# Cross-attention and a quantised feed-forward block: the query projection ahead of all keys, a GpSimd hold, ScalarE rounding

## The chip, the cores and the metric

The kernel runs on the 8 cores of one Trainium2 chip, one batch element a core; every core holds all weights. Cores do not talk to each other. The time is that of the slowest core in microseconds (us), and shorter is better. Engines are named as in the profile: PE is TensorE (matmuls), DVE is VectorE, ACT is ScalarE, POOL is GpSimd, SP is SyncE, which issues most DMAs.

## What is computed

For one core, with x of 256x256, ctx of 1601x128, 16 heads of width 128:

```python
h = layernorm(x)
q = rmsnorm((h @ Wq).reshape(256, 16, 128), gq)
k = rmsnorm((ctx @ Wk).reshape(1601, 16, 128), gk)
v = (ctx @ Wv).reshape(1601, 16, 128)
attn = softmax(einsum('qhd,khd->hqk', q, k) / sqrt(128))
x = x + einsum('hqk,khd->qhd', attn, v).reshape(256, 2048) @ Wo
# feed-forward, bitlinear: activations rounded to 8 bits, weights to -1, 0, 1 by their mean magnitude
def weight_quant(w):
    scale = 1 / clip(mean(abs(w)), 1e-5)
    return clip(round(w * scale), -1, 1) / scale
h = gelu(silu(bitlinear(layernorm(x), w1, b1)))
x = x + bitlinear(layer_norm(h) * g + b, w2, b2)
```

## The kernel before

**Precision.** Most products are made as three bf16 matmuls (upper by upper, upper by lower, lower by upper). The upper half of a float32 is read in place; the lower half is made by a subtraction on another engine (`wk_lower`, `wq_lower`, `wkT_lower`, `split_ctx` on POOL; `p_lower`, `o_lower`, `acc_lower` and others on DVE).

**Keys.** The context has NT = 13 tiles of 128 rows (the last of 65). The normalised keys are never made. A raw key projection ("k", t, g) of tile t and head group g (4 heads, 4 groups) serves only for its sums of squares. ACT squares it out of PSUM: either as four pieces of 128 columns, each summed as it goes (L479), or, for the jobs in `BY_VECTOR`, as one plain square of 512 columns into `sq` (L472) that DVE sums (L718). `k_scales` on DVE makes the inverse roots, ten tiny dependent instructions (L741, then `rsqrt`, L671 to L679); they enter as the scale of the exponential. The first group's roots are made in two parts, tiles 0 to 6 (`K_PART`) and 7 to 12.

**Queries.** ("q", t, g) projects them, ACT copies and squares them, `q_scales` on DVE makes the roots, `normalise_q` on POOL multiplies, ("turn", i) transposes on PE, ("wk", i) takes them through the key weights. `qp_lo` (L752) is the last thing a pair of heads needs before its scores.

**Steps.** There are 104 steps: 8 pairs of heads, each with 13 context tiles. I call the 13 steps of a pair a unit. In step n PE makes the scores of step n + 3 (LAG), then the jobs listed in AT[n], then the weighted sum of step n. ACT makes the exponential of a step (L535, two instructions), then the jobs of AT[n - 3]. DVE makes the lower half of the probabilities (L643) and adds them up (L779). In steps named by `f32_tiles` the weighted sum is one float32 matmul (L1191) and DVE makes no lower half. Before the steps come the jobs of BEFORE: two x tiles, two keys (`project_first`), two q, five keys, turn, two keys, wk. All queues are in order: what waits holds up everything behind it.

**POOL's order.** wq_lower(0), wkT_lower(0), normalise_q(0), half of split_ctx, wk_lower(1), normalise_q(1), the other half, and then wq_lower(1) and on, with no wait but those for their inputs. Late in the steps it rounds the feed-forward weights (`ternary`: 4 parts of three instructions, L409 to L411) once ACT has summed their magnitudes (L554) and DVE has made the means.

**SP's order.** x, Wk group 0, four tiles of the transposed context, Wq group 0, the other tiles, WkT group 0, the g vectors, ctx, and the rest. The feed-forward weights overwrite wq and are loaded after the last q projection.

Of the kernel before, what the change touches and what calls it, by code (L numbers as in the profile page):

```python
# [23 lines left out]
def xattn_ffn(nc, x, ctx, ctxT, Wq, Wk, WkT, WvT, Wo, gq, gk, w1T_in, b1, ln_g, ln_b, w2T_in, b2, out):  # L24
# [28 lines left out]
    K_FIRST = 2  # L53
    CT_TILES = 4
# [46 lines left out]
    BY_VECTOR = [j for i, j in enumerate(SQUARES) if j[0] == "k" and (i < early_k + 2 and i % 3 != 2 or i % 3 == 1)]  # L101
# [1218 lines left out]
```

## Time and profile before

| what | value |
|---|---|
| median of 2 runs | 298.53 us (297.82 to 299.25) |
| the profiled execution's own time | 297.64 us |
| its span on the slowest core | 295.8 us, granted clock 0.919 |
| spans of all cores | 294.0 to 295.8 us |
| busy: PE, DVE, ACT, POOL | 82%, 85%, 66%, 18% of the span |
| chain that ended last | PE 49%, DVE 25%, no visible cause 12%, ACT 8%, DMA 3% |

A timeline row gives start, duration, engine, line, operation, output and input with shapes, the count of merged instructions, and in brackets the idle time before it with what ended it. PE durations are modelled ends and overlap; the distance of two starts is the better price.

### The profile page before, as it was taken

The page shows a single profiled execution, that of the slowest core. Times are in us where ns is not written, and L with a number is a line of the kernel's source. Part 1 is how long each engine was busy: PE and PEld are TensorE (multiplying, and loading weights), DVE is VectorE, ACT ScalarE, POOL GpSimd, SP SyncE. Part 2 cuts the span into 40 slices and gives each one's busy share as a digit, 9 for nine tenths or more (in the row PEclk, how much of TensorE's full clock was granted, in tenths as well). Part 3 has the DMA queues.
Part 4 walks back from the last instruction along what each step waited for, and adds up shares of the span by engine and source line. Part 5 has one row for each costly group of instructions (what it writes and reads, how often), then busy time and mean ns, then how long its engine had stood idle before and what let it go on. Part 6 is the DMA issues. An engine that isn't in the chain of part 4 may idle for free.

```text
span 295.8 us, 4102 instructions; the slowest of 8 cores (294.0 to 295.8 us)
## 1 busy us (share of the span) xinstructions
PE 241.4 (82%) x1150; PEld 116.1 (39%) x1172; DVE 250.3 (85%) x523; ACT 194.3 (66%) x615; POOL 53.6 (18%) x49
## 2 busy tenths in 40 slices
PE   8494198999699999999699999999999985754105
PEld 3131044443355445444354444555554532311103
DVE  5289768768889878689998897999978999899896
ACT  2266099897757896989479968767798844216051
POOL 2217320000900000008000000300000995021010
PEclk9869589999989999999999999999999999967557
DMA  6889940000000000000000004900000000000001
GB/s 139 195 203 323 352 149 0 0 2 1 0 0 3 0 1 2 0 0 1 3 0 0 3 0 150 276 3 0 2 1 0 1 2 1 0 0 0 1 0 35
DMA packets 6180, 13.69 MB, mean 46 GB/s; under 512 B 717, under 2 KB 3214, under 8 KB 5646
## 3 DMA queue, kind: packets, MB, share of 16 engines
q1 hardware_dynamic: 6158, 13.44, 15.7%
q8 instruction: 9, 0.15, 0.2%
q14 instruction: 13, 0.11, 0.1%
HBM read 13.17 MB, written 0.26 MB: 45 GB/s over the span
## 4 chain that ended last, share of the span: by engine, by line
PE 49%; DVE 25%; issue 12%; ACT 8%; DMA 3%; POOL 1%; SPq 0%; DVEq 0%; ACTq 0%; POOLq 0%
PE bank L1033 15%; PE bank L1034 15%; PE bank L1035 14%; DVE acc L779 7%; ACT squares_out L479 4%; DMA wq_all<-in_Wq 3%; ACT p_f L535 3%; DVE p_lo L643 2%; PE bank L1119 2%; PE bank L1208 1%; DVE n2k L718 1%; PE bank L1191 1%; PE bank L1100 1%; DVE p_f L912 1%; DVE x_res L802 1%
## 5 line engine op out<-in xcount | busy, mean ns | idle before, releaser
L535 ACT ACTIVATE p_f<-bank,guard,rk 128x256 f32<-128x256 f32 (+1 forms) x208 | 106.9, 575 | 48.5 <-PE bank L1035 47.7
L643 DVE TENSOR_TENSOR p_lo<-p_f 128x512 bf16<-128x512 f32 (+1 forms) x94 | 68.7, 731 | 22.0 <-ACT p_f L535 20.7
L779 DVE TENSOR_TENSOR acc<-acc,p_f 128x512 f32<-128x512 f32 (+1 forms) x88 | 68.3, 776 | 0.8 <-ACT p_f L535 0.7
L1033 PE MATMUL bank<-qp_hi,cT_hi 128*128 128x512 bf16 (+1 forms) x102 | 39.6, 388 | 7.7 <-issue 7.6
L479 ACT ACTIVATE squares_out<-bank 128x128 bf16<-128x128 f32 x156 | 41.7, 313 | 0.6 <-PE bank L1035 0.6
L1034 PE MATMUL bank<-qp_lo,cT_hi 128*128 128x512 bf16 (+1 forms) x104 | 40.3, 387 | 0.1
L1035 PE MATMUL bank<-qp_hi,cT_lo 128*128 128x512 bf16 (+1 forms) x103 | 40.0, 388 | 0.0
L1033 PE MATMUL bank<-p_f,c_hi 128*128 128x512 bf16 (+1 forms) x87 | 34.0, 391 | 5.4 <-DVE p_lo L643 5.1
L479 ACT ACTIVATION_READ_ACCUMULATOR squares_out<-bank 128x1 f32 x156 | 36.5, 246 | 0.0
L1035 PE MATMUL bank<-p_f,c_lo 128*128 128x512 bf16 (+1 forms) x92 | 35.8, 390 | 0.2
L398 POOL TENSOR_TENSOR qf<-qf,rq 128x512 f32<-128x512 f32 x8 | 10.1, 1274 | 142.2 <-DVEq L735 142.2
L1034 PE MATMUL bank<-p_lo,c_hi 128*128 128x512 bf16 (+1 forms) x91 | 34.6, 380 | 0.4
L1033 PE MATMUL bank<-wk_f,cT_hi 128*128 128x512 bf16 x49 | 19.3, 394 | 2.0 <-ACT squares_out L479 1.0
L1034 PE MATMUL bank<-wk_lo,cT_hi 128*128 128x512 bf16 x50 | 18.9, 378 | 0.1
L1033 PEld LDWEIGHTS bank<-qp_hi,cT_hi 128*128 128x128 bf16 (+1 forms) x104 | 10.4, 100 | 21.9 <-issue 10.6
L1035 PE MATMUL bank<-wk_f,cT_lo 128*128 128x512 bf16 x47 | 18.2, 387 | 0.0
L1034 PEld LDWEIGHTS bank<-qp_lo,cT_hi 128*128 128x128 bf16 (+1 forms) x104 | 10.3, 99 | 15.7 <-issue 4.1
L1035 PEld LDWEIGHTS bank<-qp_hi,cT_lo 128*128 128x128 bf16 (+1 forms) x104 | 10.3, 99 | 13.0 <-issue 1.3
L1033 PEld LDWEIGHTS bank<-p_f,c_hi 128*128 128x128 bf16 (+1 forms) x94 | 9.2, 97 | 15.7 <-DVE p_lo L643 8.7
L718 DVE TENSOR_REDUCE n2k<-sq 128x4 f32<-128x512 f32 x21 | 13.9, 676 | 1.2 <-ACT sq L472 1.1
L802 DVE SCALAR_TENSOR_TENSOR x_res<-bank,rec,x_res 128x256 f32<-128x256 f32 x32 | 13.9, 474 | 1.0 <-PE bank L1035 0.8
L409 POOL TENSOR_SCALAR wq_all<-wq_all,w_inv 128x1024 f32<-128x1024 f32 x4 | 7.2, 1788 | 37.8 <-DVE w_inv L813 37.8
(184 smaller groups left out, 397.0 us busy)
## 6 DMA issues: line engine op xcount, KB each, us to landing
wq_all<-in_Wq SPq DMA_DIRECT2D x4, 512.0 KB, 13.0
wo_f<-in_Wo SPq DMA_DIRECT2D x1, 2048.0 KB, 17.6
wk_f<-in_Wk SPq DMA_DIRECT2D x4, 256.0 KB, 10.6
wvT<-in_WvT SPq DMA_DIRECT2D x1, 1024.0 KB, 12.2
wq_all<-in_w1T SPq DMA_DIRECT2D x1, 1024.0 KB, 6.7
wq_all<-in_w2T SPq DMA_DIRECT2D x1, 1024.0 KB, 10.5
ctx_f<-in_ctx SPq DMA_DIRECT2D x1, 768.0 KB
wkT_f<-in_WkT SPq DMA_DIRECT2D x1, 768.0 KB, 9.7
```

Of the source, the lines that this page charges most:

```text
L398: pool.tensor_tensor(q4, q4, r4, ALU.mult).then_inc(q_normed, 1)
L409: link(pool.tensor_scalar(w, w, w_inv[:, k // 2:k // 2 + 1], ROUND, ALU.mult, ALU.add))
L479: ins = act.activation(squares_out[:, n % 2, h], src[:, h], ACT.Square, accum_out=sums[:, j:j + 1])
L535: e = act.activation(p_f[0:rows, t, q], bank[0:rows, s, q], ACT.Exp, scale=rk[0:rows, g, at + j:at + j + 1], bias=guard[0:rows, 1:2])
L643: dve.tensor_tensor(dst, src, hi, ALU.subtract).then_inc(made, 1)
L718: dve.tensor_reduce(n2k[:, g, 4 * t:4 * t + 4], sq[:, m % SQ_RING, :].rearrange("p (h d) -> p h d", h=4), AX.X, ALU.add).then_inc(reduced, 1)
L779: dve.tensor_tensor(acc[0:rows, u % 2, :], a, p_f[0:rows, t, :], ALU.add).then_inc(added, 1)
L802: ins = dve.scalar_tensor_tensor(out=x_res[:, c % QT, :], in0=bank[:, bank_at(i), j * DIM:(j + 1) * DIM], scalar=rec[:, u % 2, c:c + 1], i ...
L1033: pe.matmul(dst, a_hi, b_hi, start=start, stop=False)
L1034: pe.matmul(dst, a_hi, b_lo, start=False, stop=False)
L1035: return pe.matmul(dst, a_lo, b_hi, start=False, stop=stop)
L1119: last = pe.matmul(dst[:, a * DIM:(a + 1) * DIM], wvT[:, h * C:(h + 1) * C], wo_f[:, h, :], start=True, stop=True)
```

## The change

1. BEFORE is now x, x, q, q, keys 0 to 4, turn, keys 5 and 6, wk, key 7. `project_first` goes. Keys 8 to 12 of the first group are jobs of the steps -3 to -1, which now can have jobs. K_PART is 5.
2. SP loads x, Wq group 0, five context tiles, Wk group 0, the other tiles. The four g loads are issued from ACT, ahead of its first work. Wk group 2 comes ahead of WvT and Wo.
3. DVE makes the lower halves of Wk and of the context after x's, makes the guard after q_scales, five instructions of the first key roots before the turn's lower half and the other five after it. The upper half of ctx (`c_hi`) is made after all jobs of BEFORE, in two parts.
4. POOL makes normalise_q(0), 5 tiles of split_ctx, normalise_q(1), 8 tiles, and waits for the second part of the first key roots before any lower half of group 1; later groups are held back in the same way until a group's roots are made.
5. Key jobs in the steps are all summed on ACT; only 5 keys in BEFORE are left in `BY_VECTOR` (21 before).
6. The rounding of the weights is on ACT, 4 parts of two instructions (Identity with a rounding constant as bias, then Sign), one instruction at each even step from step 80 on. The magnitudes are summed from step 70 on (83 before).
7. `f32_tiles`: one tile in unit 0, two in units 1 to 4, three in units 5 to 7: 18 in all (10 before). den and out jobs come one step later.

```diff
-    K_FIRST = 2
-    CT_TILES = 4
+    CT_TILES = 5
-    early_k = 9
-    K_PART = 7
-    BEFORE = [("x", 0, 0), ("x", 1, 0)] + [("k", t, g) for t, g in k_all[:K_FIRST]] + [("q", 0, 0), ("q", 1, 0)]
-    BEFORE += [("k", t, g) for t, g in k_all[K_FIRST:7]] + [("turn", 0, 0)]
-    BEFORE += [("k", t, g) for t, g in k_all[7:early_k]] + [("wk", 0, 0)]
+    K_PART = 5
+    early_k = 8
+    BEFORE = [("x", 0, 0), ("x", 1, 0), ("q", 0, 0), ("q", 1, 0)] + [("k", t, g) for t, g in k_all[:K_PART]]
+    BEFORE += [("turn", 0, 0)] + [("k", t, g) for t, g in k_all[K_PART:7]] + [("wk", 0, 0)] + [("k", t, g) for t, g in k_all[7:early_k]]
...
-    WEIGHTS_AT = 6 * NT + 9
+    WEIGHTS_AT = 5 * NT + 9
+    ROUND_AT = WEIGHTS_AT + LAG + 3
...
-        room = 2 if n % NT == 0 and n < 5 * NT or n in (1, 3, 8, 12, 14) else 1 if not AT[n] or AT[n][0][0] == "den" else 0
+        if n < 2:
+            return 2
+        if n in (3, 8, 14) or n % NT == 0 and n < 5 * NT:
+            return 2
+        return 1 if all(j[0] in ("den", "turn") for j in AT[n]) else 0
...
-    BY_VECTOR = [j for i, j in enumerate(SQUARES) if j[0] == "k" and (i < early_k + 2 and i % 3 != 2 or i % 3 == 1)]
+    BY_VECTOR = [j for i, j in enumerate(SQUARES) if j[0] == "k" and (i < early_k + 2 and i % 3 != 2)]
...
-        return () if u < 4 else (6,) if u == 4 else (3, 6, 9)
+        return (6,) if u == 0 else (4, 8) if u < 5 else (3, 6, 9)
@@ block.sync @@
+            load_wq(0)
+            sp.dma_start(cT_f[:, a:b], ctxT[:, a:b]).then_inc(ld_cT[0], 16)
             load_wk(0)
-            sp.dma_start(cT_f[:, a:b], ctxT[:, a:b]).then_inc(ld_cT[0], 16)
-            load_wq(0)
@@ block.gpsimd @@
             normalise_q(0)
-            split_ctx(0, NT // 2)
+            split_ctx(0, 0, K_PART)
+            normalise_q(1)
+            split_ctx(1, K_PART, NT)
+            pool.wait_ge(rk_made, 2)
             wk_lower(1)
-            normalise_q(1)
-            split_ctx(NT // 2, NT)
+            wq_lower(1)
+            wkT_lower(1)
+            wk_lower(2)
             for g in range(1, G4):
-                wq_lower(g)
-                if g + 1 < G4:
-                    wk_lower(g + 1)
-                wkT_lower(g)
                 normalise_q(2 * g)
                 normalise_q(2 * g + 1)
-            for k in range(4):
-                ternary(k)
+                if g + 1 < G4:
+                    pool.wait_ge(rk_made, g + 2)
+                    if g + 2 < G4:
+                        wk_lower(g + 2)
+                    wq_lower(g + 1)
+                    wkT_lower(g + 1)
@@ block.scalar @@
+            def ternary():
+                act.wait_ge(w_inverted, 1)
+                act.wait_ge(consts, 4)
+                for k in range(4):
+                    w = (w1_f, w2_f)[k // 2][:, k % 2 * F:(k % 2 + 1) * F]
+                    act.activation(w, w, ACT.Identity, scale=w_inv[:, k // 2:k // 2 + 1], bias=round_up[:, 0:1]).then_inc(w_rounded, 1)
+                    yield
+                    act.wait_ge(w_rounded, k + 1)
+                    act.activation(wT[:, k * F:(k + 1) * F], w, ACT.Sign, bias=round_down[:, 0:1]).then_inc(w_ternary, 1)
+                    yield
...
-            cT_upper(0)
+            act.dma_start(g_cols[:, 0:1], gq.rearrange("(d a) -> d a", a=1)).then_inc(ld["g"], 16)
+            act.dma_start(g_cols[:, 1:2], gk.rearrange("(d a) -> d a", a=1)).then_inc(ld["g"], 16)
+            act.dma_start(g_rows[:, 0, :], gq.partition_broadcast(P)).then_inc(ld["g"], 16)
+            act.dma_start(g_rows[:, 1, :], gk.partition_broadcast(P)).then_inc(ld["g"], 16)
             for i in range(len(BEFORE)):
+                if JOBS[i] == ("q", 0, 0):
+                    cT_upper(0)
                 do_job(i)
@@ block.vector @@
-            wk_lower0()
-            cT_lower(0)
+            early = k_scales(0, K_PART, 0)
             for i in range(len(BEFORE)):
                 do_job(i)
                 if JOBS[i] == ("x", QT - 1, 0):
+                    wk_lower0()
+                    cT_lower(0)
                     cT_lower(1)
-                elif JOBS[i] == ("q", 0, 0):
-                    whole(scales_and_guard())
                 elif JOBS[i] == ("q", QT - 1, 0):
                     whole(q_scales(0))
-                    dve.wait_ge(ld["ctx"], 32)
-                    dve.tensor_copy(c_hi[:], ctx_f[:]).then_inc(c_hi_made, 1)
+                    whole(scales_and_guard())
+                elif JOBS[i] == ("k", K_PART - 1, 0):
+                    for _ in range(5):
+                        next(early)
                 elif JOBS[i] == ("turn", 0, 0):
-                    whole(k_scales(0, K_PART, 0))
+                    whole(early)
+            dve.wait_ge(ld["ctx"], 32)
+            for t0, t1 in ((0, K_PART), (K_PART, NT)):
+                dve.tensor_copy(c_hi[:, t0:t1, :], ctx_f[:, t0:t1, :]).then_inc(c_hi_made, 1)
```

## Rows read from the trace of the kernel before

**Rows 1.** The page: its head, one costly group of DVE, one DMA issue.

```profile
span 295.8 us, 4102 instructions; the slowest of 8 cores (294.0 to 295.8 us)
...
L718 DVE TENSOR_REDUCE n2k<-sq 128x4 f32<-128x512 f32 x21 | 13.9, 676 | 1.2 <-ACT sq L472 1.1
...
wq_all<-in_w2T SPq DMA_DIRECT2D x1, 1024.0 KB, 10.5
```

**Rows 2.** Windows: stretch, its length, then busy us of PE, PEld, DVE, ACT, POOL.

```profile
27.28:37.26 9.98, 2.39 (x10) 1.08 (x11) 7.86 (x13) 0.60 (x2) 5.38 (x5) 0.62 0.99 351
37.26:65.04 27.78, 26.85 (x120) 12.18 (x121) 20.32 (x42) 25.58 (x106) 1.58 (x2) 0.95 0.12 37
65.04:99.30 34.26, 31.39 (x153) 15.45 (x155) 29.73 (x59) 25.76 (x101) 7.68 (x5) 0.95 0.00 1
99.30:128.40 29.10, 28.72 (x146) 13.96 (x147) 23.04 (x43) 24.65 (x92) 0.00 (x0) 1.00 0.00 1
128.40:159.10 30.70, 27.75 (x146) 14.09 (x148) 29.13 (x56) 24.06 (x91) 6.11 (x4) 1.00 0.00 1
...
205.90:226.70 20.80, 20.68 (x105) 10.57 (x106) 18.01 (x32) 18.09 (x37) 0.00 (x0) 1.00 0.01 1
226.70:250.10 23.40, 19.15 (x94) 9.06 (x94) 22.73 (x29) 13.12 (x26) 17.98 (x12) 1.00 0.00 1
```

**Rows 3.** Timeline from 0 to 28 us: the query projection and its roots.

```profile
11.72 1.89 POOL L383 TENSOR_TENSOR wq_lo<-wq_all 128x1024 bf16<-128x1024 f32 x1 [9.21 <-DMA wq_all<-in_Wq]
13.76 0.58 PE L1033 MATMUL bank<-wq_all,xlnT_hi 128*128 128x512 bf16 x1 [4.42 <-POOL wq_lo L383]
15.87 2.16 DVE L643 TENSOR_TENSOR cT_lo<-wT,cT_hi 128x1152 bf16<-128x1152 f32 x1
20.74 0.17 DVE L733 TENSOR_SCALAR n2q<-n2q 128x8 f32<-128x8 f32 x1 [0.25 <-ACT squares_out L479]
```

**Rows 4.** Timeline from 27 to 38 us: the first key roots and the first scores.

```profile
28.58 1.80 DVE L672 TENSOR_SCALAR rk<-nk 128x28 int32<-128x28 int32 x1
30.30 1.90 POOL L383 TENSOR_TENSOR wq_lo<-wq_all 128x1024 bf16<-128x1024 f32 x1
35.70 0.59 PE L1033 MATMUL bank<-qp_hi,cT_hi 128*128 128x512 bf16 x1 [7.58 <-issue]
37.26 1.02 ACT L535 ACTIVATE p_f<-bank,guard,rk 128x256 f32<-128x256 f32 x2 [8.51 <-PE bank L1035]
```

**Rows 5.** Timeline from 242 to 249 us: steps beside the rounding on POOL.

```profile
242.61 1.02 PE L1191 MATMUL bank<-p_f,ctx_f 128*128 128x512 f32 x2
245.56 1.52 DVE L779 TENSOR_TENSOR acc<-acc,p_f 128x512 f32<-128x512 f32 x1
247.22 1.02 ACT L535 ACTIVATE p_f<-bank,guard,rk 128x256 f32<-128x256 f32 x2 [1.88 <-PE bank L1035]
248.44 0.68 DVE L779 TENSOR_TENSOR acc<-acc,p_f 128x512 f32<-128x512 f32 x1
```

**Rows 6.** Waits of PE, 37 to 250 us: for what, total us, times, longest.

```profile
PE bank L1033 <- DVE rec L793: 2.6, 1, 2.6
```

**Rows 7.** Groups of ACT by shape: count, busy us, mean ns.

```profile
L535 ACT ACTIVATE p_f<-bank,guard,rk 128x256 f32<-128x256 f32 x192 | 98.7, 576 | 45.3 <-PE bank L1035 44.5 <-issue 0.5
L472 ACT ACTIVATE sq<-bank 128x512 f32<-128x512 f32 x21 | 12.9, 627 | 0.9 <-PE bank L1051 0.8
L554 ACT ACTIVATE f_q<-wq_all 128x1024 bf16<-128x1024 f32 x4 | 4.3, 1066 | 0.0
L451 ACT ACT_TABLE_LOAD x1 | 1.3, 1283 | 0.7 <-PEq L1314 0.7
```

**Rows 8.** Chain that ended last: start, duration, one key's four summed squares.

```profile
19.68 1.04 ACT squares_out L479 x8
```

**Rows 9.** Timeline, 179 to 193 us: a feed-forward weight's load, the exponential of step 70.

```profile
179.59 0.43 SPq L343 DMA_DIRECT2D wq_all<-in_w2T  x1
...
191.67 1.02 ACT L535 ACTIVATE p_f<-bank,guard,rk 128x256 f32<-128x256 f32 x2 [0.50 <-PE bank L1035]
```

More of the change, by code:

```diff
@@ L79, in xattn_ffn, with room @@
     for u in range(U):
-        AT[u * NT + (10 if u == 0 else 7 if u < 5 else 0)].append(("wvo", u, 0))
+        AT[u * NT + (11 if u == 0 else 7 if u < 5 else 0)].append(("wvo", u, 0))
         if u:
-            AT[u * NT + 1].append(("den", u - 1, 0))
-            AT[u * NT + 3].append(("out", u - 1, 0))
-            AT[u * NT + 5].append(("out", u - 1, 1))
-    WEIGHTS_AT = 6 * NT + 9
+            AT[u * NT + 2].append(("den", u - 1, 0))
+            AT[u * NT + 4].append(("out", u - 1, 0))
+            AT[u * NT + 6].append(("out", u - 1, 1))
+    WEIGHTS_AT = 5 * NT + 9
+    ROUND_AT = WEIGHTS_AT + LAG + 3
     AT[WEIGHTS_AT].append(("weights", 0, 0))
     left = k_all[early_k:]
-    for n in range(STEPS):
-        room = 2 if n % NT == 0 and n < 5 * NT or n in (1, 3, 8, 12, 14) else 1 if not AT[n] or AT[n][0][0] == "den" else 0
-        for _ in range(room):
-            if left:
+    def room(n):
+        if n < 2:
[3 more added lines that the diff above has]
+        return 1 if all(j[0] in ("den", "turn") for j in AT[n]) else 0
+    for n in range(-LAG, STEPS):
+        for _ in range(room(n)):
+            if left and not (n < 2 and left[0][1]):
                 t, g = left.pop(0)
-                assert n <= (2 * g * NT - 10 if g else 2), (n, t, g)
+                assert n <= (2 * g * NT - 10 if g else K_PART - LAG), (n, t, g)
                 AT[n].append(("k", t, g))
@@ L1035, in product @@
                 return pe.matmul(dst, a_lo, b_hi, start=False, stop=stop)
-            def project_first(i):
-                jobs = range(i, i + K_FIRST)
-                for part, (a, b) in enumerate(((cT_hi, wk_hi), (cT_hi, wk_lo), (cT_lo, wk_hi))):
-                    if part == 0:
-                        pe.wait_ge(cT_hi_made, 1)
-                        pe.wait_ge(ld_wk[0], 16)
-                    elif part == 1:
-                        pe.wait_ge(wk_lo0_made, 1)
-                    else:
-                        pe.wait_ge(cT_lo_made, 1)
-                    for j in jobs:
-                        t = JOBS[j][1]
-                        last = pe.matmul(bank[:, bank_at(j), :], a[:, t * P:(t + 1) * P], b[:, 0:W], start=(part == 0), stop=(part == 2))
-                        if part == 2:
-                            last.then_inc(projected, 1)
             def bank_free(i):
@@ L1242, in _ @@
                 pe.matmul(bank[:, 7, :], zeros[:, 0:P], zeros[:], start=True, stop=True)
-            do_job(0)
-            do_job(1)
-            project_first(2)
-            for i in range(2 + K_FIRST, len(BEFORE)):
+            for i in range(len(BEFORE)):
                 do_job(i)
             pe.wait_ge(consts, 2)
-            for n in range(LAG):
-                scores(n)
             i = len(BEFORE)
-            for n in range(STEPS):
+            for n in range(-LAG, STEPS):
                 if n + LAG < STEPS:
```

38 lines of the change are left out of this document (18 added, 20 removed).

## The prediction

> **What bounds the kernel now.** The views were read in this order: the page's head, the windows cut at the exponential that starts each unit, the timelines of the start and of two other stretches, the waits of PE, and ACT's groups by shape.
>
> The span is 295.8 us, beside 297.64 us as the execution's time, so 1.8 us lie around it [rows 1]. Both are a little under the median of the runs, 298.53. I make the sum against 297.64.
>
> The windows [rows 2] show three kinds of stretch. (a) From 27.28 to 37.26 nearly nothing runs on PE (2.39 us busy) and ACT (0.60), while DVE and POOL are busy together for 7.86 and 5.38 us. (b) From 37.26 to 65.04 ACT is busy 25.58 of 27.78 us: it sets the pace. (c) In the later units PE does. The cleanest is 99.30 to 128.40, PE 28.72 of 29.10 us busy, POOL 0. Two units with POOL work, 65.04 to 99.30 and 128.40 to 159.10, leave PE idle for 2.9 and 3.0 us, and the last, 226.70 to 250.10 with the rounding on POOL (17.98 us), for 4.3 us. So three of the places where PE idles are places where POOL works beside DVE.
>
> What POOL does to DVE can be read in single rows. A root instruction of 28 columns takes 1.80 us in the gap [rows 4], where one of 8 columns takes 0.17 us with POOL idle [rows 3]. The addition of 512 columns takes 1.52 us beside the rounding and 0.68 us after it [rows 5], and ACT then waits 1.88 us for PE. PE's longest wait for DVE's reciprocal is 2.6 us [rows 6]; it lies in the unit from 128.40, behind POOL's work there.
>
> The trace agrees with a rule of the Trainium skill, SBUF — State Buffer, section "Who interferes with whom": a VectorE instruction with two SBUF inputs, or in a two-port mode, and a GpSimd instruction lock each other out for a whole instruction, while a reduction never contends. The lock would make a tiny instruction cost what is left of GpSimd's (1.80 beside 1.9 us).
>
> **The start.** The first scores begin at 35.70 and the first exponential at 37.26 [rows 4]. I follow the new order to the same point.
> - Wq group 0 lands at 11.7 us [rows 3], fourth of the loads, after 1.25 MB. Now it is second, after 0.75 MB. By bytes it would land at 7.3; nothing gained is the other end. I take 8.5, nearer the first, since only the small g loads can come between. With POOL's 1.9 us the q projection starts at 10.5 instead of 13.76.
> - This is not all gained. DVE makes the lower half of the last context tiles ahead of the q roots, and that ends at 18.0 (15.87 + 2.16 [rows 3]); the bytes ahead of this load are the same. So the q roots start at 18.0 instead of 20.74: 2.7 us.
> - Behind them on DVE, with small instructions at 0.2 (0.17 and the gap): ten q roots to 20.0, the guard's five to 21.0, three reductions at 0.68 [rows 1] to 23.0, five key roots to 24.0, the turn's lower half at about 0.7 (the 0.68 of another 512-wide instruction [rows 5]) to 24.7, five roots to 25.7, a reduction to 26.4, `qp_lo` to 27.1. POOL makes normalise_q(0) and then waits for `c_hi`, so it doesn't touch the roots. PE's turn and wk and ACT's copies fit between.
> - The first exponential comes 0.7 us after the scores' start at TensorE's full clock and 1.6 at half (35.70 to 37.26, granted clock 0.62 there [rows 2]). I take 28.0, a gain of 9.3 us. Bounds: 6.5 if Wq lands as late as before (the rest of the order is kept), 11 if DVE waits for nothing.
> - The g loads, issued from ACT, cost nothing by what covers them: ACT is first needed at about 7 us. With that cover gone they cost under 1 us. Wk group 2 moves ahead of transfers needed only later: nothing.
> - `c_hi` and both parts of split_ctx move behind the first exponential, about 4.5 us of POOL that doubles DVE's instructions there. In this stretch ACT leads and DVE is busy 20.32 of 27.78 us [rows 2]; its slack hides it. Uncovered, it costs 3 us.
>
> **The steps, unit by unit.** An exponential pair takes ACT 1.02 us, 0.93 where the next overlaps. A key summed on ACT is 1.04 us [rows 8], one squared for DVE 0.63 [rows 7], some 0.55 net of overlap, so each of the 16 moved squares costs ACT 0.45 to 0.5 and frees 0.68 of DVE.
> - Unit 0 (ACT's): 12 keys at 1.04 instead of 7 at 1.04 and 3 at 0.55, so 12.5 instead of 8.9 us, less 0.4 that ACT waited on a slow PE. 31.0 instead of 27.8: 3.2 lost. The hold before wk_lower(1) asks for twelve tiles' squares, ten roots (2 us) and a 1 us subtraction before PE's next key: ACT has about three exponentials for that, so 0 to 1 us, taken as in the 31.0.
> - Unit 1 (PE's): against the clean 29.10 it has two q less (2.7), two turns (1.0), a wk and a wvo more (1.5), and two float32 tiles at 0.2. That is 29.3, and 0.7 for DVE beside POOL. 30.0 for 34.3: 4.3 gained.
> - Unit 2: one key more (0.66) and two float32 tiles: 1.1 lost. ACT rises from 24.65 to about 26.3 of 30.2, still under PE.
> - Unit 3: the 2.6 us wait goes, less 0.4: 2.2 gained. Unit 4: a key less, a tile more: 0.5 gained.
> - Unit 5 takes the magnitudes (four of 1066 ns [rows 7]) and unit 6 the rounding: seven instructions at about 1.1 (the magnitude's price; neither Identity nor Sign at this width is in the trace, bounds 0.9 and 1.3). ACT was busy 18.09 of 20.80 in unit 6 with the magnitudes in it [rows 2]: less 5.1, plus 7.7, so 20.7. That is on the edge, and I charge 0.4 in each.
> - Unit 7: without POOL it goes at the pace of 205.90 to 226.70, 1.6 us a step, so 12 steps take 19.3 instead of 23.4: 4.1 gained.
> - The tail: DVE is no longer behind at the last exponential: 1.1 gained. The feed-forward part is not touched.
>
> A float32 tile: four passes (two instructions, start to next start 0.86 [rows 5]) for three at 0.22. The eight added ones are in the above (1.7 us); they spare DVE 0.69 each.
>
> The magnitudes now start at step 70. The second weight was issued at 179.59 and took 10.5 us [rows 9, 1], landing at 190.1, 1.6 us ahead of step 70's exponential. Each us later than that is a us for ACT, less its lead.
>
> **Sum.** 9.3 - 3.2 + 4.3 - 1.1 + 2.2 + 0.5 - 0.8 + 4.1 + 1.1 = 16.4 us. 297.64 - 16.4 = 281.2, so 281.
>
> **Rivals.**
> - *The start gives less.* Wq is held by x or by g, or DVE meets `c_hi` and POOL in the first steps: 9.3 becomes 5. For it: the landings depend on 16 engines shared by all loads. 285 to 286.
> - *ACT takes the pace in units 1 to 4.* The 13 moved squares outside unit 0, at 0.47, land on the path: 6.1 us, 287. It decides where a unit's ACT work passes PE's; unit 2 stands at 26.3 of 30.2, which speaks against, but bunches of keys (two a step) are longer than ACT's lead.
> - *Sign is not in the table set that is loaded.* Each Sign then brings a load there and a load back, eight at 1.28 us [rows 7]: 10.3 us on an ACT that has no slack left in unit 6, with some 2 us hidden in unit 7: 289. Against it: the trace loads once and then runs Copy, Square, Exp and Abs. The Trainium skill, ScalarE: Activation LUTs, section on table sets, names relu, copy, identity and abs as present in every set and doesn't name sign in that list; its rule speaks against the new Sign, and its 2.7 us a switch would make 21.6 us of it. The trace's 1.28 is used.
> - *Slower than before.* PE, waiting on ACT in unit 0, is granted half its clock, as from 27.28 to 37.26 (0.62 [rows 2]). Three matmuls then take 1.28 us for 0.66. It takes 105 matmuls of 512 columns at the low level to lose the 22 us that make it slower by over 2%, most of the unit's 120. Then 281 + 26 = 307. Against: under the same pace of ACT the clock was 0.95 from 37.26 to 65.04.
> - *The change doesn't free DVE.* POOL's lower halves for later groups still run beside DVE, only later, so units 1 and 3 stay as they are: 281 + 6.5 = 287.5. The roots are spared, the additions are not; I count it with the ACT rival.
> - *The second weight lands late*, or several of these together: 292 to 298.
>
> **How the numbers follow.** Forecast 281: 0.62. A start that gives less: 0.14. ACT or POOL in units 1 to 4: 0.11. Table loads: 0.04. Better than 277 (PE never kept waiting: its work alone would end 9 us sooner than I have it): 0.03. Late weight or a heap: 0.04. Half clock: 0.02. The range 277 to 288 leaves out the last four and the upper edges of the second and third, some 0.2. A change of 2%, 6 us, is about what a measurement of this kernel can tell; so faster 0.94, same 0.04, slower 0.02.
>
> **What the new profile would show.** First exponential at 28, with small key roots of 0.2 us each; q projection starting at 10.5; the first unit at 31 us with ACT over 90% busy; units 1 and 3 at 30.0 and 28.5; the last at 19.3 with additions of 0.68; only one table load ahead of Gelu's. Wrong would be: Wq landing after 10 us, a wait of ACT for the second weight, ACT near 100% busy in units 2 or 3, or loads around Sign.

## The result, and the profile after

The changed kernel takes 295.64 us (median of 11 runs) where the kernel before, measured beside it, takes 299.12 (10 runs). The ratio is 0.985, 95% interval 0.981 to 0.989: 1.5% faster, which is less than the 2% that counts as faster here, and far from 281. (The medians here and below are over all runs; a ratio leaves out the slow runs, in which half of the chip's cores ran at a lower clock, so they don't divide exactly.) The profiled execution took 293.92 us.

The page's span, chain and two DMA queues, beside [rows 1]:

```profile
span 291.7 us, 4172 instructions; the slowest of 8 cores (285.6 to 291.7 us)
...
q1 hardware_dynamic: 5582, 13.31, 15.0%
q10 hardware_dynamic: 576, 0.13, 0.5%
...
PE 62%; DVE 19%; ACT 7%; issue 6%; DMA 5%; SPq 1%; DVEq 0%; ACTq 0%
```

The second queue is new: 576 packets with 0.13 MB are the four g loads, now issued from ACT. DMA holds 5% of the chain.

Windows of the slowest core, 4, the last stretch of the start and then cut at each unit's first exponential, the answer to [rows 2]: length, busy us of PE, PEld, DVE, ACT, POOL, granted clock, DMA share, GB/s.

```profile
22.30:32.63 10.33, 5.12 (x22) 2.34 (x24) 8.94 (x24) 3.54 (x12) 1.63 (x2) 0.85 1.02 321
...
32.60:70.90 38.30, 32.29 (x127) 13.56 (x128) 22.75 (x40) 29.73 (x142) 10.99 (x7) 0.86 0.22 69
70.90:102.00 31.10, 28.94 (x147) 14.70 (x149) 26.14 (x51) 26.50 (x115) 8.09 (x5) 1.00 0.00 1
102.00:131.80 29.80, 29.64 (x146) 14.29 (x147) 19.94 (x38) 27.69 (x128) 0.00 (x0) 1.00 0.00 1
131.80:161.70 29.90, 28.05 (x144) 14.24 (x146) 25.05 (x51) 25.82 (x112) 6.36 (x4) 1.00 0.00 1
...
208.20:229.60 21.40, 21.29 (x108) 10.73 (x108) 19.00 (x36) 20.19 (x36) 0.00 (x0) 1.00 0.00 1
229.60:248.02 18.42, 17.85 (x91) 8.98 (x91) 15.90 (x29) 14.79 (x29) 0.00 (x0) 1.00 0.01 1
```

The table sets the slowest cores side by side (the one before is the core of [rows 2]), with the terms of the prediction. The last column is the median over the eight cores of the changed kernel, against which the experiments are read: the units' medians repeat within about 0.2 us from kernel to kernel where nothing in them is changed (unit 5 apart, 21.8 to 22.6), while the first exponential differs from core to core.

| stretch, us | before | after | gained | predicted | after, median of cores |
|---|---|---|---|---|---|
| to the first exponential | 37.3 | 32.6 | 4.7 | 9.3 | 30.8 (27.9 to 32.6) |
| unit 0 | 27.7 | 38.3 | -10.6 | -3.2 | 37.7 |
| unit 1 | 34.3 | 31.1 | 3.2 | 4.3 | 31.1 |
| unit 2 | 29.1 | 29.8 | -0.7 | -1.1 | 29.8 |
| unit 3 | 30.7 | 29.9 | 0.8 | 2.2 | 29.9 |
| unit 4 | 24.9 | 24.7 | 0.2 | 0.5 | 24.7 |
| units 5 and 6 | 42.7 | 43.2 | -0.5 | -0.8 | 43.2 |
| unit 7 to its last exponential | 23.4 | 18.4 | 5.0 | 4.1 | 18.4 |
| from there to the end | 45.7 | 43.7 | 2.0 | 1.1 | 43.7 |
| sum | 295.8 | 291.7 | 4.1 | 16.4 | |

Of the 12.3 us that are missing, unit 0 holds 7.4 and the start 4.6. The rest is 0.3.

**The start.** Timeline of core 4, 0 to 33 us, against [rows 3, 4]:

```profile
9.38 1.89 POOL L390 TENSOR_TENSOR wq_lo<-wq_all 128x1024 bf16<-128x1024 f32 x1 [6.81 <-DMA wq_all<-in_Wq]
...
11.41 0.39 PE L1060 MATMUL bank<-wq_all,xlnT_hi 128*128 128x512 bf16 x1 [3.17 <-POOL wq_lo L390]
...
16.26 0.69 DVE L666 TENSOR_TENSOR wk_lo<-wk_f 128x512 bf16<-128x512 f32 x1 [7.13 <-DMA wk_f<-in_Wk]
...
19.47 1.01 DVE L756 TENSOR_SCALAR n2q<-n2q 128x8 f32<-128x8 f32 x1
...
22.43 1.05 DVE L684 TENSOR_TENSOR g_cols<-g_cols 128x1 f32<-128x1 f32 x1
22.43 1.04 POOL L405 TENSOR_TENSOR qf<-qf,rq 128x512 f32<-128x512 f32 x1 [1.98 <-DVEq L758]
...
24.54 1.86 DVE L741 TENSOR_REDUCE n2k<-sq 128x4 f32<-128x512 f32 x3
26.51 0.18 DVE L764 TENSOR_SCALAR n2k<-n2k 128x20 f32<-128x20 f32 x1
...
31.07 0.58 PE L1060 MATMUL bank<-qp_hi,cT_hi 128*128 128x512 bf16 x1 [1.18 <-issue]
32.63 1.02 ACT L537 ACTIVATE p_f<-bank,guard,rk 128x256 f32<-128x256 f32 x2 [2.11 <-PE bank L1062]
```

Wq comes nearly when forecast (9.4 for 8.5) and q is projected at 11.4. Then DVE stands for 7.1 us with nothing to do, until Wk lands at 16.3. It is 12.2 to 16.3 over the cores, where before DVE took it at 7.7 to 8.5 us on the four cores on which it waited for it at all. The lower halves of Wk and of the context stand ahead of the q roots on DVE, so these begin at 19.5, not 18.0. The key roots go as forecast, 0.18 us each with POOL idle, where one took 1.80 before. The chain as a whole doesn't: from the start of the q roots to the first exponential it takes 13.2 us here (12.1 as the median of the cores), where the prediction has 10.0. The guard's five instructions take 2.2 us for 1.0: the first of them, a single column, takes 1.05 beside POOL's `normalise_q(0)` of 1.04. The first q root takes 1.01 beside POOL's `wkT_lower(0)`. And the first exponential comes 1.56 us after the scores' start, the price of half the clock, where 0.9 was taken.

**Unit 0.** Timeline of core 4, 43 to 58 us, POOL, DVE and PE:

```profile
43.96 1.04 POOL L386 TENSOR_TENSOR wk_lo<-wk_f 128x512 bf16<-128x512 f32 x1 [6.61 <-DVEq L766]
44.96 2.34 POOL L390 TENSOR_TENSOR wq_lo<-wq_all 128x1024 bf16<-128x1024 f32 x1
...
48.71 1.48 POOL L386 TENSOR_TENSOR wk_lo<-wk_f 128x512 bf16<-128x512 f32 x1
...
45.47 2.38 DVE L802 TENSOR_TENSOR acc<-acc,p_f 128x512 f32<-128x512 f32 x1
47.77 1.52 DVE L666 TENSOR_TENSOR p_lo<-p_f 128x512 bf16<-128x512 f32 x1
...
51.87 0.74 DVE L770 SCALAR_TENSOR_TENSOR qT_lo<-bank,g_cols,qT_hi 128x512 bf16<-128x512 f32 x1
...
45.15 0.39 PE L1060 MATMUL bank<-wk_f,cT_hi 128*128 128x512 bf16 x1 [2.41 <-POOL wk_lo L386]
...
52.66 0.40 PE L1060 MATMUL bank<-wk_f,cT_hi 128*128 128x512 bf16 x1 [3.48 <-DVE qT_lo L770]
...
54.59 0.63 PE L1060 MATMUL bank<-qp_hi,cT_hi 128*128 128x512 bf16 x1
```

and two windows of it (columns as above):

```profile
46.80:48.60 1.80, 1.80 (x6) 0.60 (x4) 1.80 (x2) 1.01 (x6) 1.80 (x2) 0.50 0.00 0
53.70:56.70 3.00, 3.00 (x8) 1.02 (x7) 0.00 (x0) 1.58 (x10) 0.00 (x0) 0.50 0.00 0
```

PE waits twice. First for `wk_lo` of group 1, which POOL may not begin before the roots of group 0 are done. Then for `qT_lo` of turn 1: jobs share three PSUM banks in turn, so the third job after the turn can't start until DVE has read the turn's bank. DVE comes to it late. It has made the ten roots and then does four additions and lower halves at 1.5 to 2.4 us, because the lower halves that the hold has let go in one block run beside them (0.68 each after it). After each of the two waits, of 2.4 and 3.5 us, PE runs for a while at half its clock (granted 0.50, starts 0.43 us apart instead of 0.22), from 46.9 to 48.6 and from 53.7 to 56.7. Unit 0 has a granted clock of 0.86, every later unit 1.00.

**The rounding.** Groups of ACT by shape, core 4:

```profile
L566 ACT ACTIVATE wq_all<-wq_all,round_up,w_inv 128x1024 f32<-128x1024 f32 x4 | 5.0, 1258 | 0.0
...
L569 ACT ACTIVATE wT<-wq_all,round_down 128x1024 bf16<-128x1024 f32 x4 | 4.7, 1166 | 0.0
...
L453 ACT ACT_TABLE_LOAD x1 | 1.3, 1283 | 2.7 <-issue 2.7
L634 ACT ACT_TABLE_LOAD x1 | 1.3, 1283 | 0.0
```

One load at the start and one ahead of Gelu: Sign brought none. Identity took 1258 ns and Sign 1166, for 1.1 taken.

### The profile page after: what moved, and what is told of

Its sections match the earlier page's. It is cut to its first block, busy times and chain, and to the rows that moved or that the text cites. A ratio compares the mean times of both kernels' runs of the same rounds, so it can differ in the third digit from the quotient of the medians.

```text
span 291.7 us, 4172 instructions; the slowest of 8 cores (285.6 to 291.7 us)
## 1 busy us (share of the span) xinstructions
PE 242.4 (83%) x1142; PEld 116.9 (40%) x1164; DVE 227.3 (78%) x500; ACT 211.2 (72%) x735; POOL 39.0 (13%) x39
## 4 chain that ended last, share of the span: by engine, by line
PE 62%; DVE 19%; ACT 7%; issue 6%; DMA 5%; SPq 1%; DVEq 0%; ACTq 0%
PE bank L1062 18%; PE bank L1060 18%; PE bank L1061 17%; PE bank L1202 5%; DMA wk_f<-in_Wk 5%; ACT squares_out L481 4%; ACT p_f L537 3%; DVE acc L802 2%; PE bank L1130 2%; PE bank L1219 1%; DVE qT_lo L770 1%; DVE p_f L935 1%; DVE f_h L709 1%; DVE x_res L825 1%; DVE f_am L941 1%
## 5 line engine op out<-in xcount | busy, mean ns | idle before, releaser
L666 DVE TENSOR_TENSOR p_lo<-p_f 128x512 bf16<-128x512 f32 (+1 forms) x86 | 62.0, 721 | 35.7 <-ACT p_f L537 34.8
L802 DVE TENSOR_TENSOR acc<-acc,p_f 128x512 f32<-128x512 f32 (+1 forms) x88 | 66.1, 751 | 3.7 <-ACT p_f L537 3.3
L481 ACT ACTIVATE squares_out<-bank 128x128 bf16<-128x128 f32 x220 | 59.2, 322 | 6.2 <-PE bank L1062 5.9
L481 ACT ACTIVATION_READ_ACCUMULATOR squares_out<-bank 128x1 f32 x220 | 51.6, 255 | 0.0
L1060 PE MATMUL bank<-qp_hi,cT_hi 128*128 128x512 bf16 (+1 forms) x99 | 38.3, 387 | 1.3 <-issue 1.2
L1062 PE MATMUL bank<-p_f,c_lo 128*128 128x512 bf16 (+1 forms) x84 | 32.8, 390 | 0.1
L1061 PE MATMUL bank<-p_lo,c_hi 128*128 128x512 bf16 (+1 forms) x84 | 31.9, 380 | 0.2
L405 POOL TENSOR_TENSOR qf<-qf,rq 128x512 f32<-128x512 f32 x8 | 10.8, 1367 | 103.1 <-DVEq L758 103.1
L1062 PE MATMUL bank<-wk_f,cT_lo 128*128 128x512 bf16 x52 | 21.0, 405 | 0.0
L1202 PE MATMUL bank<-p_f,ctx_f 128*128 128x512 f32 x36 | 18.5, 595 | 0.0
L1060 PEld LDWEIGHTS bank<-qp_hi,cT_hi 128*128 128x128 bf16 (+1 forms) x104 | 10.3, 99 | 16.4 <-issue 6.4
L1060 PEld LDWEIGHTS bank<-wk_f,cT_hi 128*128 128x128 bf16 x52 | 5.3, 102 | 20.1 <-DVE qT_lo L770 7.4
L1062 PEld LDWEIGHTS bank<-p_f,c_lo 128*128 128x128 bf16 (+1 forms) x86 | 8.3, 96 | 11.3 <-issue 0.3
## 6 DMA issues: line engine op xcount, KB each, us to landing
wvT<-in_WvT SPq DMA_DIRECT2D x1, 1024.0 KB, 12.3
wq_all<-in_w2T SPq DMA_DIRECT2D x1, 1024.0 KB, 10.1
```

The lines of the kernel that those rows point to most:

```text
L405: pool.tensor_tensor(q4, q4, r4, ALU.mult).then_inc(q_normed, 1)
L481: ins = act.activation(squares_out[:, n % 2, h], src[:, h], ACT.Square, accum_out=sums[:, j:j + 1])
L666: dve.tensor_tensor(dst, src, hi, ALU.subtract).then_inc(made, 1)
L802: dve.tensor_tensor(acc[0:rows, u % 2, :], a, p_f[0:rows, t, :], ALU.add).then_inc(added, 1)
L1060: pe.matmul(dst, a_hi, b_hi, start=start, stop=False)
L1061: pe.matmul(dst, a_hi, b_lo, start=False, stop=False)
```

## The experiments

Numbers of a part are the median over the eight cores of the run's own profile. "Start" is the first exponential. "Time" is the median of the kernel's runs, and the ratio is to the kernel before as measured in the same series (medians of 298.56 to 299.58). Where only one or two runs were made the time is weak evidence, and the parts are what is read. The experiments ran on two chips; kernels with the same loads begin alike on both (28.0 and 27.4).

| kernel | start | unit 0 | unit 1 | unit 2 | unit 3 | unit 6 | unit 7 | time | ratio to before |
|---|---|---|---|---|---|---|---|---|---|
| before | 36.6 | 27.6 | 32.6 | 29.1 | 31.5 | 20.9 | 23.4 | 299.12 | |
| after | 30.8 | 37.7 | 31.1 | 29.8 | 29.9 | 21.4 | 18.4 | 295.64 | 0.985 |
| no hold | 31.1 | 37.5 | 31.1 | 29.8 | 29.9 | 21.4 | 18.4 | 295.19 | 0.983 (0.975 to 0.992) |
| two lower halves early | 33.4 | 35.6 | as after | | | | 18.4 | 294.25 | 0.982 (0.973 to 0.991) |
| g loads on SP | 27.5 | 37.9 | as after | | | | 18.4 | 291.73 | 0.974 (0.966 to 0.982) |
| rounding on POOL | 32.3 | 37.7 | 31.1 | 29.8 | 29.9 | 24.0 | 19.3 | 297.51 | 0.994 (0.991 to 0.997) |
| turn 1 early | 31.8 | 33.6 | as after | | | | 18.4 | 293.35 | one run |
| lower halves late | 31.0 | 34.2 | as after | | | | 18.4 | 293.18 | one run |
| these two, g on SP | 28.0 | 33.3 | as after | | | | 18.4 | 287.66 | 0.963 (0.959 to 0.967) |
| and Wk's half first | 27.4 | 29.6 | 31.1 | 29.8 | 29.9 | 21.4 | 18.4 | 285.55 | 0.954 (0.949 to 0.960) |
| old share of squares | 32.1 | 37.5 | 31.2 | 29.8 | 29.4 | 21.4 | 18.4 | 294.15 | one run |
| g on SP, Wk loaded first | 31.6 | 37.9 | as after | | | | 18.4 | 296.3 | one run |
| old float32 tiles | 32.3 | 37.4 | 32.6 | 29.4 | 30.2 | 21.4 | 18.4 | 296.58 | one run |
| before, g loads on ACT | 40.5 | 27.6 | 32.6 | 29.1 | 31.5 | 20.9 | 23.4 | 303.22 | two runs, 302.52 and 303.92 |

### Is it the hold?

```diff
             split_ctx(1, K_PART, NT)
-            pool.wait_ge(rk_made, 2)
             wk_lower(1)
```

> The changed kernel without GpSimd's wait for the second part of the first key roots. Theory A: the first unit of steps is 10 us longer than before because that wait puts seven GpSimd instructions (with c_lo's) and the key lower half that TensorE needs into steps 0 to 4, beside VectorE. Without the wait TensorE's 2.4 us wait for wk_lo goes, the first unit is 34 to 36 us on the cores' median (changed kernel 37.6), and the time 2 to 3 us shorter than the changed kernel, about 292; the roots get slower, by 1 to 2 us. Theory B: the first unit is long because ScalarE has 12 summed keys there: no change, within 0.5 us.

Unit 0 is 37.5 us: nothing changes, so the hold is not the price by itself. Theory A has missed. Theory B forecast this too, but the waits speak against it, and in the runs further down unit 0 falls with ScalarE's keys as they are. The waits of ACT and of PE in unit 0 of core 4 (total, times, longest) show why:

```profile
ACT p_f L536 <- DVEq L765: 4.8, 1, 4.8
```

```profile
PE bank L1059 <- DVE qT_lo L769: 6.8, 1, 6.8
```

The same four lower halves now run from 38.4 to 45.1, beside the additions ahead of the roots. The roots are late for ACT, and `qT_lo` for PE, in one wait of 6.8 us where there were two of 2.4 and 3.5. The work on POOL is what costs, wherever in this stretch it lies.

```diff
             normalise_q(0)
+            wk_lower(1)
+            wq_lower(1)
             split_ctx(0, 0, K_PART)
...
             pool.wait_ge(rk_made, 2)
-            wk_lower(1)
-            wq_lower(1)
             wkT_lower(1)
```

> The changed kernel with wk_lower(1) and wq_lower(1) moved into the 8 us in which GpSimd stands idle ahead of c_hi; wkT_lower(1) and wk_lower(2) stay behind the wait. Theory A: the start is as in the changed kernel within 0.5 us (they end as the key roots begin), the first unit is 32 to 34 us, the time about 290 to 291, 4 to 5 us under the changed kernel. Theory B (ScalarE's summed keys): first unit 37 to 38 as it is, time within 0.5 us of the changed kernel's 295.

Two of the four made ahead of the steps take 2.1 us off unit 0, less than expected. The start was later in this run by 2.6 us, so most of it didn't show in the time. Of these, 1.3 us are there before the two instructions run: the q roots begin at 20.0 us for 18.7, with Wk landing at 16.2 for 13.6. From the q roots on the chain takes 13.5 us, where it takes 11.9 to 12.3 in the other changed kernels: these 1.4 us go with the two instructions, which now run beside DVE's guard and reductions.

### Two causes in unit 0, taken away one at a time

Turn 1 ahead of the steps that meet POOL's block:

```diff
-    AT[2].append(("turn", 1, 0))
+    AT[-1].append(("turn", 1, 0))
```

> The changed kernel with the transpose of the second pair of heads (turn 1) in step -1 instead of step 2. Theory T: the first unit takes 37.8 us (27.6 before) because VectorE makes the lower half of this transpose only after the block of ten roots and six more instructions, and TensorE stands at the key job that reuses its PSUM bank (waits of 3.5 to 6.8 us in the traces), then runs at half its clock. With the transpose ahead of the roots that wait goes: first unit 32 to 34 us. Rival B, ScalarE's summed keys set the pace: 37 us or more. Nothing else moves.

Unit 0 falls to 33.6 us, as Theory T has it, and PE's wait for `qT_lo` is gone from it; one of 3.1 us for `wk_lo` is left. The time fell only to 293.35, since the slowest core of this run began at 36.7.

The other way, the turn as it was, and POOL's last two lower halves held until `qp_lo` of the second pair is made:

```diff
             wq_lower(1)
+            pool.wait_ge(qp_lo_made, 2)
             wkT_lower(1)
```

> The changed kernel with wkT_lower(1) and wk_lower(2) on GpSimd held until the second pair's qp_lo (step 8); both are needed from step 15 on. Theory A (GpSimd beside VectorE ahead of turn 1's lower half): two VectorE instructions go from 1.52 to 0.68 us, so the first unit is 1.5 to 2 us shorter, 36 us. If GpSimd in these steps costs nothing: 37.8 as it is.

34.2 us, less than the 36 expected. PE's wait for `qT_lo` shrinks from 3.1 to 4.7 us, over the cores, to 1.4 to 1.7 us on six of them. On the other two it stays at 3.0, and there unit 0 still takes 37.0 and 37.8. So either of the two, the queueing of the turn behind the block or the block's length beside DVE, is worth about 4 us. Both together, with the g loads back on SP (their edit is below):

> Turn 1 in step -1, the two lower halves held as in the run before, and the g loads on SyncE's queue. If the causes add up: first exponential at 27.5 to 29 us, first unit 31 to 32.5 us, the other units as in the changed kernel; time about 285 to 287 us, 4% under before. If one cause hid behind the other, the first unit stays above 34 and the time near 290.

33.3 us, above the 31 to 32.5 of causes that add up and only 0.3 under the turn alone: they are two ways of taking away the same wait. What is left in unit 0 of core 4 is one wait of PE (total, times, longest), here of the three edits together:

```profile
PE bank L1061 <- POOL wk_lo L390: 3.3, 1, 3.3
```

It is the first thing that the hold delays. The last edit takes this one instruction out of the hold:

```diff
             normalise_q(0)
+            wk_lower(1)
             split_ctx(0, 0, K_PART)
...
             pool.wait_ge(rk_made, 2)
-            wk_lower(1)
             wq_lower(1)
```

> Edit: as the kernel with three edits (turn 1 early, gain loads on SyncE, held lower halves after both normalisations), and wk_lower(1) taken out of the hold, right behind the first normalisation. Theory (TensorE's last extra wait in unit 0, some 3.0 us, is for wk_lo of key jobs (t,1), which the hold sends late): unit 0 falls from 33.3 to 30.5 to 31.5 us, the start stays at 27 to 29, the other units as they are, time about 285. Rival (another value, qT_lo or a root, is late at the same place): the wait changes its name, unit 0 stays over 32.8, time 287 to 288.

Unit 0 is 29.6 us, below the 30.5 to 31.5 expected, and the time 285.55, 4.6% under the kernel before. The window of unit 0 on core 4 (columns as above):

```profile
30.90:60.50 29.60, 27.71 (x129) 12.37 (x128) 25.16 (x42) 28.47 (x142) 10.06 (x6) 1.00 0.35 126
```

and PE's waits in it:

```profile
PE bank L1061 <- DVE p_lo L667: 1.2, 1, 1.2
PE bank L1061 <- ACT squares_out L486: 0.7, 1, 0.7
```

ACT is busy 28.47 of 29.60 us. This is the state that the prediction described for unit 0, with the clock at its higher level all through (granted 1.00). Both parts of split_ctx still lie early in it, and no wait of PE for DVE falls beside them: the slack hides them, as the prediction has it. The 1.2 us for `p_lo` fall beside `wq_lower(1)`, behind the roots.

### The start: the g loads

```diff
 (SP)
             load_wk(0)
...
+            sp.dma_start(g_cols[:, 0:1], ...); sp.dma_start(g_cols[:, 1:2], ...)
+            sp.dma_start(g_rows[:, 0, :], ...); sp.dma_start(g_rows[:, 1, :], ...)
 (ACT)
-            act.dma_start(g_cols[:, 0:1], ...)   and the three others
```

> The changed kernel with the four g loads back on SyncE's queue behind WkT group 0, as before. Theory C: on ScalarE's queue their small packets share the 16 engines with the large loads and hold them up (98 and 71 GB/s from 8 to 12 us, where before had 231 and 190). Then Wk group 0 lands 2 to 3 us sooner (changed kernel 12.2 to 16.3 us over the cores), the first exponential comes at 28 to 29 us on the median (changed 30.8), and the time falls by 2 us. Rival D: it is the order of Wq and Wk alone: the landings and the first exponential stay within 0.5 us.

The first exponential comes at 27.5, 3.3 us earlier. Wk lands at 10.8 (median of the cores; 13.6 before this edit). Timeline of core 4:

```profile
9.68 0.69 DVE L666 TENSOR_TENSOR wk_lo<-wk_f 128x512 bf16<-128x512 f32 x1 [0.69 <-DMA wk_f<-in_Wk]
...
14.39 0.17 DVE L756 TENSOR_SCALAR n2q<-n2q 128x8 f32<-128x8 f32 x1 [0.35 <-ACT squares_out L485]
```

The q roots begin at 15.2 as a median (14.4 here), 2.8 us sooner than the 18.0 of the prediction, and from there the first exponential takes 12.3 us, 2.3 more than its 10.0. That 27.5 lies within 0.5 of the forecast 28.0 is two errors that cancel. Of the kernels of the table with the large loads in the changed order, the three with the g loads on SP begin at 27.4 to 28.0, and the eight with them on ACT at 30.8 to 33.4. The control is the kernel before with the same four loads moved the other way, from SP to ACT:

> Edit: the kernel before with its four gain loads issued first on ScalarE's queue. Theory A (their small packets hold up the large first loads on all DMA engines): the rate between 8 and 12 us falls under 150 GB/s from 190 to 231 on the slowest core, the first exponential comes 1.5 to 4 us later than 36.5, time 300 to 303. Theory B (the late landing belongs to the order of SyncE's loads and the gain loads are harmless): rate and first exponential as before within 0.7 us, time 297 to 300.

There the first exponential comes 3.9 us later (40.5) and Wq's lower half begins at 13.4 to 16.8 us instead of 9.9 to 12.3. Windows of core 4 (columns as above), first the kernel before:

```profile
2.00:8.00 6.00, 4.71 (x19) 1.94 (x17) 3.37 (x16) 0.02 (x1) 0.51 (x4) 1.00 0.97 178
8.00:12.00 4.00, 2.18 (x8) 0.55 (x6) 2.09 (x5) 1.63 (x4) 1.27 (x1) 0.85 0.97 324
```

then the kernel before with the g loads on ACT:

```profile
2.00:8.00 6.00, 5.53 (x15) 1.86 (x13) 2.74 (x15) 1.28 (x1) 0.51 (x4) 1.00 0.69 101
8.00:12.00 4.00, 1.05 (x5) 0.53 (x6) 1.67 (x4) 1.00 (x3) 0.00 (x0) 0.77 0.77 148
```

and the changed kernel, and it with the g loads on SP:

```profile
2.00:8.00 6.00, 5.45 (x19) 2.15 (x17) 3.37 (x16) 1.32 (x2) 0.57 (x6) 1.00 0.60 146
8.00:12.00 4.00, 0.83 (x5) 0.33 (x5) 0.76 (x2) 0.67 (x2) 1.89 (x1) 1.00 0.53 84
```

```profile
2.00:8.00 6.00, 6.00 (x19) 2.26 (x17) 3.38 (x16) 0.19 (x2) 0.93 (x7) 1.00 0.90 217
8.00:12.00 4.00, 2.43 (x13) 1.08 (x12) 2.94 (x6) 2.06 (x7) 1.61 (x2) 1.00 0.77 229
```

The last figure of each line is the rate. Core 4 is among the cores on which the window from 8 to 12 us shows the largest difference; on most cores of the changed kernel the rate has recovered by then (median 260 GB/s, against 212 with the g loads on SP). The window from 2 to 8 us is the better evidence. Over the eight cores of the kernel before the rate there is 174 to 192 GB/s, and with the g loads on ACT 101 to 157: the two don't overlap. In the changed kernel it is 146 to 196 (median 162), and 177 to 239 (median 212) with them on SP.

So it is shown both ways that issuing the g loads from ACT at the very start costs 3.3 to 3.9 us of the start. The edits move the loads to another queue and to another time at once. No run issues them first on SP's queue or late on ACT's, so which of the two costs the time stays open.

Is the new order of the large loads worth something, then? The same kernel with the g loads on SP, and Wk loaded first again:

```diff
-            load_wq(0)
-            sp.dma_start(cT_f[:, a:b], ctxT[:, a:b]).then_inc(ld_cT[0], 16)
             load_wk(0)
+            sp.dma_start(cT_f[:, a:b], ctxT[:, a:b]).then_inc(ld_cT[0], 16)
+            load_wq(0)
```

> Edit: gain loads on SyncE as in the run before with that edit alone, and SyncE's order of the first loads as in the kernel before (Wk, first part of ctx turned, Wq). Theory A (the keys' roots end the start, so Wk's landing decides): Wk in by about 10 us, Wq by about 13, first exponential within 1 us of the 27.5 of the same kernel with Wq first. Theory B (query projection first is what brings the start forward): first exponential 1.5 to 4 us later. Unit 0 stays at 37.9.

The first exponential falls back from 27.5 to 31.6, 4.1 us later, nearest to Theory B (the last kernel above, on the same chip as this run, has 27.4). Wk is there at 8.8 us, but Wq's projection begins at 13.2 for 10.1. So of the 9.1 us that the start can give (36.6 to 27.5), the order of the loads gives about 4.

### The other parts

The rounding back on POOL, as in the kernel before (its three instructions for each part, after the last `normalise_q`), with ACT's magnitudes where the change has them:

```diff
+            for k in range(4):
+                ternary(k)          # POOL, L409 to L411 of the kernel before
...
-                if n == ROUND_AT:
-                    sums = ternary()
-                if n < ROUND_AT or n % 2 == 0:
-                    next(sums, None)
+                next(sums, None)
```

> The changed kernel with the rounding of the weights back on GpSimd (three instructions a part), still with the magnitudes summed from step 70 on. If the last unit's 18.4 us (23.4 before) are owed to the rounding leaving GpSimd, 18 us of GpSimd come back beside VectorE at steps 78 to 90 and cost 4 to 5 us in units 6 and 7: about 299. If the gain there is owed to the float32 tiles or the later den and out jobs: no more than 1 us.

Windows of units 6 and 7 of core 4:

```profile
206.10:230.10 24.00, 20.99 (x102) 9.81 (x102) 23.67 (x32) 14.59 (x30) 18.49 (x12) 1.00 0.00 1
230.10:249.40 19.30, 18.65 (x94) 9.53 (x96) 18.52 (x33) 13.06 (x26) 0.00 (x0) 1.00 0.00 1
```

POOL is busy 18.49 us in unit 6 and DVE 23.67 of 24.00. Unit 6 is 2.6 us longer and unit 7 0.9: the rounding on ACT is worth 3.5 us, a little less than the 4 to 5 expected, of the 4.4 that units 6 and 7 gained (44.2 to 39.8). What gave the other 0.9 wasn't tried.

The key squares shared between ACT and DVE by the old rule:

```diff
-    BY_VECTOR = [... (i < early_k + 2 and i % 3 != 2)]
+    BY_VECTOR = [... (i < early_k + 2 and i % 3 != 2 or i % 3 == 1)]
```

> The changed kernel with a third of the keys of the steps again squared for VectorE to sum, by the rule of before. If ScalarE's summing of all keys costs time in the steps: first unit 1 us shorter and unit 2 (29.8 us, 29.1 before) 0.5 to 0.7 shorter. If it is hidden and VectorE is the one relieved: unit 2 unchanged, and units 1 and 3 0.5 us longer or more.

Unit 3 is 0.5 us shorter with it, unit 0 0.3, the others within 0.1, so neither expectation holds. Summing every key on ACT brings nothing here, and costs 0.8 at most.

The float32 tiles of the kernel before (none in units 0 to 3, one in unit 4):

```diff
-        return (6,) if u == 0 else (4, 8) if u < 5 else (3, 6, 9)
+        return () if u < 4 else (6,) if u == 4 else (3, 6, 9)
```

> Edit: the changed kernel with the float32 tiles of the kernel before (none in units 0 to 3, one in unit 4). Theory A (DVE is not the pace any more in units 1 to 3, and the extra tiles cost nothing): units 1 to 4 within 0.3 us of 31.1, 29.8, 29.9, 24.6. Theory B (the tiles save VectorE work that paces): units 1 to 3 longer by 0.5 to 1.5 us each, time 297 to 299. Theory C (they cost TensorE time on the path): each shorter by 0.2 to 0.9 us.

Unit 1 is 1.5 us longer without them, unit 3 0.3; units 0 and 2 are 0.4 shorter each and unit 4 0.2. The eight tiles pay most where POOL works beside DVE (8.09 us in unit 1, nothing in unit 2): about 1 us net. And without them unit 1 takes 32.6 us, as in the kernel before.

## Why the prediction was wrong

**What held.** The reading of the kernel before: POOL beside DVE is what costs in the late units. Taking the rounding off POOL gave what it promised (18.4 for 19.3 in unit 7), with no table load for Sign, and Identity and Sign at 1.26 and 1.17 us for the 1.1 taken, inside the bounds of 0.9 and 1.3. The rival of the table loads is out. Units 2, 4, 5 and 6 are within 0.6 us of their terms, and ACT doesn't take the pace in units 1 to 4 (27.69 of 29.80 us at most, and 0.5 us in unit 3 by the run with the old share of squares): that rival is out too. Units 1 and 3 gave 1.1 and 1.4 us less than forecast, unit 7 and the tail 0.9 more each.

The gains of units 1 and 3 are read against one core. In the kernel before unit 1 takes 34.3 us on the core of [rows 2] and two others, and 32.6 on the remaining five; unit 3 takes 30.8 on that core and three others, and 32.1 to 32.3 on the other four. As medians the changed kernel gains 1.5 us in each, not the forecast 4.3 and 2.2. In unit 1 the float32 tiles alone account for it, since without them it takes 32.6 again. So the rival "the change doesn't free DVE", which the prediction counted with the ACT rival, holds for unit 1 on most cores.

**The step that failed: unit 0, the hold.** "0 to 1 us, taken as in the 31.0" was reached by asking whether ACT has enough work until PE's next key. That priced the length of the held chain, and not what it lets go at its end. Two things were left out. POOL's four lower halves (6.3 us of POOL), which had run partly in the gap ahead of the steps, came down as one block beside DVE, just after its two us of roots. The prediction charges POOL beside DVE in unit 1 and, for `c_hi` and split_ctx, lets DVE's slack of 7 us hide it; it has no term for this block, and slack over 28 us doesn't help a value that PE needs now. And the turn, left where it was, now had its reader on DVE behind that block, with PE's third job after it in the same bank. The edit that moves the turn gives 4.1 us back, the one that holds two halves longer 3.5, both with Wk's half first 8.1. Of the 10.1 us that unit 0 lost (27.6 to 37.7), 2.0 stay, less than the 3.2 forecast for ACT's squares. The half clock, which the slower rival wanted for the whole unit, came in it for about 8 us on core 4: the first 3.6, carried over from the start, and 4.7 after the two waits.

**The term that was mis-sized: the start, 9.3.** It gave 4.7 on core 4, less even than the lower bound of 6.5. The 4.6 that are missing are two parts of the chain on DVE: the q roots begin 1.5 us late (19.5 for 18.0), and from them to the first exponential 13.2 us pass for 10.0.

- The late roots are owed to the g loads. The failed line is "The g loads, issued from ACT, cost nothing ... With that cover gone they cost under 1 us". That priced ACT's time to issue them, which is hidden (four issues, up to 2.6 us, and ACT idle until 8), and not what 576 small packets do to the large transfers: 3.3 us of the start. Most of it doesn't show against the forecast, by luck: the 18.0 is when DVE ends the lower half of the last context tiles on the latest core of the kernel before (16.2 as a median), and with the g loads on SP the roots begin at 15.2. The rival "the start gives less" named the g loads, but on Wq. Wq was held a little (its lower half begins at 9.7 us as a median for 8.0 with the g loads on SP); Wk was held more (13.6 for 10.8, and 16.3 on core 4), and it stood ahead of the q roots on DVE.
- The longer chain is a sum that was too short. "POOL makes normalise_q(0) and then waits for `c_hi`, so it doesn't touch the roots" is true of the key roots. It left out that POOL's instructions touch the guard, and on core 4 a q root, and the clock was taken nearer to full than it was. This part is there in every kernel with the change, as a median 11.9 us at the least for 10.0. The 9.1 us of the kernel with the g loads on SP are therefore near the forecast 9.3 by the cancelling of the two, and not because each step was right.

The prediction also has one core for all. The time is the slowest core's, and the first exponentials spread more after the change: 35.7 to 37.7 us before, 27.9 to 32.6 after, 26.6 to 32.8 with the g loads on SP.

A rule of the Trainium skill bears on the g loads, DMA: Bandwidth & Descriptors, section "Queues, rings and completion order": the engines take turns between queues, one packet at a time. The runs agree with it in so far as Wk lands later with the g loads on a second queue (13.6 us) than with them behind it on SP's (10.8); that the turns are the cause is not shown.

**The range.** 277 to 288 was too narrow for two independent steps priced at 0 to 1 us and at nothing, and "faster" by more than 2% had 0.94. The case "second weight late, or several together: 292 to 298" had 0.04. It holds the time, by its sum and not by its mechanism.

## What to carry to other kernels

A hold on one engine is a move of its work: list what it lets go at its end, what the engine that slows down beside it has queued there, and who waits for that queue; then move out of the hold what PE needs first. Small loads that nobody needs yet belong behind the urgent large ones on the same queue; ahead of them on a free engine's queue they cost 3 to 4 us here. When a chain is pulled forward, look whether a job left in place (a transpose in a shared bank) now stands in front of the critical one: one such line was worth 4 us here.

## What was not expected of the hardware

Four loads of 0.13 MB together, in 576 packets, issued from ACT at the start, cut the rate of all transfers of their core between 2 and 8 us (medians of the cores) from 185 to 124 GB/s in the kernel before and from 212 to 162 in the changed one. The 16 DMA engines weren't even busy all that time: their share fell from 0.93 to 0.68, and from 0.91 to 0.81. That speaks for a wait inside the transfers rather than for time spent on bytes, which is argued and not shown; nor does a run show which of the four loads does it.

The loads also land at different times on the eight cores of one run, Wk from 12.2 to 16.3 us in the changed kernel. The time is that of the slowest, and the latest core's first exponential comes 1 to 5 us after the median one in the changed kernels: the last kernel's first exponential comes at 27.4 as a median and at 32.2 on the latest core, while unit 0 and all that follows differ little between them.
